# Moving the softplus polynomial, the gate projections and the turn of delta times u to other steps of a state-space stage

### What is the reference?

```python
xz = jnp.einsum('bld,ed->ble', x, inW)
xi, z = jnp.split(xz, 2, axis=-1)
xc = conv1d_causal_depthwise(xi, convW, 4 taps) + convB
u = silu(xc)
x_dbl = jnp.einsum('bld,ed->ble', u, xpW)
dt, Bm, Cm = jnp.split(x_dbl, [dt_rank, dt_rank + d_state], axis=-1)
delta = softplus(jnp.einsum('blr,dr->bld', dt, dtW) + dtB)
A = -jnp.exp(Alog)                         # d_inner 256, d_state 16

def step(h, ins):
    d_t, B_t, C_t, u_t = ins
    dA = jnp.exp(d_t[:, :, None] * A)
    h = h * dA + (d_t * u_t)[:, :, None] * B_t[:, None, :]
    y_t = jnp.einsum('bdn,bn->bd', h, C_t)
    return (h, y_t)

y = (y_scan + u * Dp) * silu(z)
out = jnp.einsum('bld,od->blo', y, outW)   # the two directions are averaged
```

### Which lines change?

The four steps of the softplus polynomial, issued one each behind scans 8, 9, 10 and 11 with `deltas` behind scan 12, are now issued as two behind scan 9, one behind scan 10, and one with `deltas` behind scan 11. GpSimd's product delta times u follows: it is issued ahead of product 12 instead of 13. Its turn by TensorE moves from steps 14 and 15 to steps 13 and 14, so that both turns are covered by the wait for all evacuated fills at step 15 (`copied`); the same wait at step 0 is dropped. The two gate projections (z) move from steps 8 and 13 to steps 14 and 15. No instruction is added or removed but that wait.

```diff
--- before.py
+++ after.py
@@ -1482,8 +1482,8 @@
 
 
 
-        AT_X, AT_SILU, AT_BC, AT_DELTA, AT_LOG, AT_CONV, AT_Z = 1, 3, 5, (6, 7), (8, 9, 10, 11, 12), (10, 12), (8, 13)
-        AT_DUT = (14, 15)
+        AT_X, AT_SILU, AT_BC, AT_DELTA, AT_LOG, AT_CONV, AT_Z = 1, 3, 5, (6, 7), (9, 10, 11), (10, 12), (14, 15)
+        AT_DUT = (13, 14)
         AT_GATE, AT_OUT, AT_TOTAL, AT_ROOT, AT_FINISH = 2, 4, 6, 7, 8
         LAG = 3
 
@@ -1690,7 +1690,7 @@
                     for s in range(S):
                         q = i * (2 * S) + d * S + s
                         if s + 1 < S or head:
-                            if s + 1 == S or (s == 0 and not (first and d == 0)):
+                            if s + 1 == S:
                                 copied(f)
                             b_rows(q + 1, d if s + 1 < S else nd, (s + 1) % S, (s + 1) % 2, spare=first and d == 0 and s == 0)
                         if s == AT_X and d == 0 and more:
@@ -1969,7 +1969,7 @@
 
             def log1p(steps, n, part):
 
-                for k in ((0,), (1,), (2,), (3,), ())[part]:
+                for k in ((0, 1), (2,), (3,))[part]:
                     dve.wait_ge(square_ready, n * len(LOG1P_PAIRS) + k + 1)
                     steps.then(nc.vector.scalar_tensor_tensor(out=poly[:], in0=square[:, k, :, :], scalar=LOG1P_PAIRS[k][1], in1=poly[:] if k else soft[:],
                                                               op0=ALU.add, op1=ALU.mult))
@@ -2025,7 +2025,7 @@
             HEAD = len(LOG1P_PAIRS)
             FIRST, per_loop = 2 * HEAD, 2 * HEAD + 2 * G
             steps = Steps(dve, dve_steps)
-            for part in range(len(AT_LOG)):
+            for part in range(3):
                 log1p(steps, 0, part)
             deltas(0)
             assert steps.n == HEAD
```

### Where does the old version spend its time?

How to read it: one execution, slowest core, us unless ns; L and a number is a source line. 1 busy time by engine, 2 the same in 40 slices (tenths; PEclk the granted TensorE clock), 3 DMA queues, 4 the chain that set the end, 5 groups by cost and what they waited for, 6 DMA issues and landing times. The chain is left out here.

```text
span 3085.6 us, 50804 instructions
## 1 busy us (share of the span) xinstructions
PE 2272.7 (74%) x20075; PEld 1438.8 (47%) x20075; DVE 2193.2 (71%) x3826; ACT 1553.5 (50%) x2527; POOL 1420.6 (46%) x1127
## 2 busy tenths in 40 slices
PE   4888766765677759989868998999999975552703
PEld 2555445543455535556534545545545543342303
DVE  4777555886677635555536889888889884888698
ACT  4888425553677742222226666665676652221460
POOL 5555243555322200000006988988988992322001
PEclk9999887887799989999989999999999997665856
DMA  1000000000000010000012222222222220000000
GB/s 40 1 2 2 9 30 18 16 17 5 1 2 1 2 47 1 1 1 1 1 33 70 87 74 70 87 74 70 87 73 70 83 70 28 18 14 8 0 0 28
DMA packets 109916, 95.52 MB, mean 31 GB/s; under 512 B 12256, under 2 KB 106352, under 8 KB 109552
## 3 DMA queue, kind: packets, MB, share of 16 engines
q1 hardware_dynamic: 109680, 92.26, 9.8%
HBM read 83.32 MB, written 2.62 MB: 28 GB/s over the span
## 5 line engine op out<-in xcount | busy, mean ns | idle before, releaser
L1939 POOL TENSOR_TENSOR mam_h<-mam_h,mam_c_all 128x1024 f32<-128x1024 f32 x256 | 658.8, 2591 | 88.9 <-DVE mam_h L2011 88.9
L2011 DVE TENSOR_TENSOR_SCAN mam_h<-mam_decay,mam_ps_b 128x1024 f32<-128x1024 f32 x256 | 574.6, 2275 | 98.2 <-PE mam_ps_b L1642 96.2
L1642 PEld LDWEIGHTS mam_ps_b<-mam_diag,mam_duT 64*128 64x128 f32 x4096 | 251.3, 190 | 219.1 <-DVE mam_h L2011 130.5
L1833 ACT ACTIVATE mam_decay<-mam_delta,mam_a_neg 128x508 f32<-128x508 f32 x512 | 331.3, 710 | 32.8 <-DVE mam_h L2011 28.6
L1642 PE MATMUL mam_ps_b<-mam_diag,mam_duT 64*128 64x128 f32 x4096 | 297.0, 287 | 54.8 <-DVE mam_h L2011 42.9
L1661 PE MATMUL mam_ps_y<-mam_h,all_ident 64*64 64x512 f32 x2048 | 255.8, 615 | 13.9 <-POOL mam_h L1939 13.9
L519 DVE TENSOR_REDUCE at_top<-at_ps_s 128x4 f32<-128x512 f32 x256 | 174.9, 683 | 121.0 <-PE at_ps_s L359 120.9
L1234 ACT ACTIVATE moe_silu<-moe_ps_g 128x512 f32<-128x512 f32 x144 | 86.0, 597 | 287.2 <-PE moe_ps_g L1181 261.0
L437 ACT COPY at_probT<-at_ps_t 128x512 f32<-128x512 f32 x256 | 145.1, 589 | 119.9 <-PE at_ps_t L344 119.7
L198 POOL TENSOR_TENSOR at_parts_rest<-at_qk,at_parts 128x256 f32<-128x256 f32 x64 | 42.9, 670 | 319.4 <-ACT at_parts L193 319.4
L1184 PE MATMUL moe_ps_u<-moe_ynT,moe_w_up 128*128 128x512 f32 x288 | 157.8, 631 | 36.0 <-DVE moe_hidden L1317 36.0
(11 more groups left out here) (348 smaller groups left out, 4940.0 us busy)
## 6 DMA issues: line engine op xcount, KB each, us to landing
mam_c_all<-mam_c_rows SPq DMA_DIRECT2D x256, 256.0 KB, 3.4
all_x_all<-in_x SPq DMA_DIRECT2D x8, 256.0 KB, 4.6
ret_xg<-all_x_all SPq DMA_DIRECT2D x32, 64.0 KB, 1.8
ret_ctx<-in_ctx SPq DMA_DIRECT2D x32, 64.0 KB, 2.0
mam_xg<-all_x_all SPq DMA_DIRECT2D x8, 256.0 KB, 4.1
xat_xg<-all_x_all SPq DMA_DIRECT2D x8, 256.0 KB, 2.4
xat_ctx<-in_ctx SPq DMA_DIRECT2D x8, 256.0 KB, 3.0
out<-qua_res SPq DMA_DIRECT2D x8, 256.0 KB, 2.3
```

The source lines that it names most:

```text
L1642: last = nc.tensor.matmul(ps_b[:, slot, odd, :, at // 2, x:x + HT], duT[r, d, s % DT, at, :], diag[r, chunk % SLOTS, at, :, :], start=True ...
L1833: last = nc.scalar.activation(decay[:, s % SLOTS, :, n, :, 1:T], src, ACT.Exp, scale=a_neg[:, d, s % DT, st:st + 1])
L1939: nc.gpsimd.tensor_tensor(flat(h[:, slot, :, :, :, :]), flat(h[:, slot, :, :, :, :]), flat(c_all[:, chunk, :, :, :, :]), ALU.mult).then_in ...
L2011: nc.vector.tensor_tensor_scan(row(h[:, s % H_SLOTS, :, :, :, :]), row(decay[:, s % SLOTS, :, :, :, :]), row(ps_b[:, s % 2, :, :, :, :]), ...
```

### What were the times without the change?

| | before |
|---|---|
| median of 3 runs | 3085.86 us |
| lowest to highest | 3084.18 to 3087.34 us |
| profiled execution, its own time | 3087.34 us |
| its span | 3085.6 us |
| PE, DVE busy over the span | 2272.7 us (74%), 2193.2 us (71%) |
| ACT, POOL busy over the span | 1553.5 us (50%), 1420.6 us (46%) |
| POOL, products of states by C (L1939) | 256 of mean 2591 ns |
| PE, DVE, ACT, POOL busy from 2100 to 2200 us of the span | 94.36, 84.57, 69.26, 88.85 us |
| DVE, scans (L2011) | 256 of mean 2275 ns |

### Did it help?

Run time went up by 0.93%.

| | before | changed |
|---|---|---|
| median of 5 runs | 3085.86 us | 3115.19 us |
| lowest to highest | 3084.18 to 3087.88 us | 3112.12 to 3117.36 us |
| ratio to before | | 1.0093, 95% interval 1.0079 to 1.0108 |
| span of the profiled execution | 3085.6 us | 3118.4 us |
| state-space stage, first scan to first GpSimd instruction of the next stage | 924.1 us | 952.1 us |

A forecast was written before the change was run, and what follows sets the result against it. GpSimd was taken to pace the state-space stage; about 0.6 and 1.9 us left per direction, over 7 and 8 directions, gave 4 + 15 = 19 us, taken as 17, for 3069 us, range 3050 to 3087.

The forecast's parts named there:

- Step 1: State-space stage: GpSimd sets the pace, waiting 3.48 us before product 9 for VectorE's scan, itself behind a 3.60 us wait for ScalarE.
- The row of 4.63 us: GpSimd's wait before the product of step 9 in the next direction, read beside 3.48 us in the one before.
- Step 2: Polynomial and delta on VectorE keep five instructions of 1.2 to 2.1 us; GpSimd gets 1.4 or 2.7 us ahead a direction.
- Step 3: Turn of the direction: a 1.13 us gate product moves ahead of the inputs of scans 0 and 1; about 0.8 us off.
- The slack of 0.6 us: The new direction's second scan was read to end near 2168.1 us, only 0.6 us before GpSimd wants it.
- The other side as it was put: Evacuation wait of step 15's gate plus 1.13 us stalls scans 0 and 1 over 2.5 us a direction: 3096 us; slower 0.14.

### Why was the prediction wrong?

**The main cause.** GpSimd paces the state-space stage; its work stayed the same (823 us) and it waited 28 us more. Two moves draw on one slack, the time by which a scan is done before GpSimd wants it behind the turn to the next direction, and together they overdraw it: the polynomial's move alone made the stage 7.4 us longer, the gates' move alone 3.3 us, the whole change 28.0 us. With the one gate of step 14 put back to step 8, the stage took 934.7 us instead of 952.1 us and the kernel 1.0045 of before instead of 1.0093. So the change costs 7.4 us by the polynomial, and nearly all the rest by that gate in the polynomial's new order.

The slack can be read in us from the start of GpSimd's delta times u: when GpSimd wants the second scan (scan 1) of the next direction, that is the end of product 0, and when that scan has ended, which is 3.5 us after TensorE begins the scan's input. The last column is GpSimd's wait behind the turn. A direction with the norm follows one without it and the other way round, hence two kinds of turn. But for before, the rows give the usual turns: a few of each trace are later, as in the kernel with the polynomial alone, where three turns of 15 have scan 1 done at 18.2 and a wait of 1.2, with the clock at 0.50 just ahead.

| kernel | scan 1 wanted at | scan 1 done at | wait measured |
|---|---|---|---|
| before, 12 turns of 15 | 13.7 | 11.7 | none |
| before, the three others | 13.7 | 12.8 to 13.2 | none |
| gates alone | 13.6 | 13.8 | 0.22 |
| polynomial alone, into the direction with the norm and out of it | 17.0 | 16.6 and 17.1 | none and 0.17 |
| changed, clock at 1.00 in step 13 | 17.0 | 17.6 or 18.0 | 0.7 or 1.10 |
| changed, clock at 0.50 in step 13 | 17.7 | 19.2 | 0.62 + 1.59 |
| changed, matmuls added, into the direction with the norm | 17.0 | 18.0 | 1.15 |
| changed, gate of step 14 put back, into the direction with the norm and out of it | 17.0 | 16.6 and 17.1 | none and 0.21 |

A turn of before with its slack of 2.0 us: scan 1 is the first of the two scans and ends at 2336.9 us; product 1 is the second of the two products and begins at 2338.8 us, with no pause behind product 0:

```profile
2334.60 4.46 DVE L2011 TENSOR_TENSOR_SCAN mam_h<-mam_decay,mam_ps_b 128x1024 f32<-128x1024 f32 x2 [1.71 <-PE mam_ps_b L1642]
...
2336.48 4.71 POOL L1939 TENSOR_TENSOR mam_h<-mam_h,mam_c_all 128x1024 f32<-128x1024 f32 x2
```

**Step 1, what bounds the stage: right for one kind of direction.** The prediction had GpSimd as the pace and VectorE's wait of 3.60 us for the squares as the cause of GpSimd's wait of 3.48 us before its state product of step 9. In the changed kernel that wait was 0.45 us. In the direction with the norm the wait before product 9 stayed at 3.00 us. The row of 4.63 us that the prediction read there was not the typical one: one norm direction had it, the others 2.99 to 3.00 us, and the 2.7 us to be saved in every such direction rested partly on it. What was gained there lies two products earlier, where GpSimd's wait behind the norm's first part went from 4.49 to 2.63 us.

**Step 2, the price of the polynomial: the step that failed.** It was priced as five instructions of 1.2 to 2.1 us that keep their length (up to 2.95 us already before), and the move as 1.4 us gained in 7 directions and 2.7 us in 8, some 31 us. Moved alone, the polynomial made the stage 7.4 us longer and the kernel 1.0037 of before (interval 1.0020 to 1.0054). The second of two steps behind one scan took 3.29 us and delta behind the last step 3.26 us. They do not run beside a GpSimd instruction but after it: with the GpSimd products of steps 9 and 11 cut to 8 elements, delta took 1.22 us. GpSimd got waits of 1.56 and 1.16 us a direction for it. So instead of 1.4 us gained, its waits in a direction without the norm fell by 0.3 us (3.7 to 3.4 us), and instead of 2.7 us gained, those in a direction with the norm grew by 0.8 us (7.7 to 8.5 us). Product 12 did become as short as forecast (2.36 instead of 3.34 us), but an expansion of B took 2.03 instead of 1.05 us in its place. The rows of before held the sign: a product beside a polynomial step took 3.25 us and one without 2.35 us, and the prediction used that only for product 12.

The Trainium skill says this of the memory ports (SBUF — State Buffer, "Who interferes with whom"): a VectorE instruction with two inputs in SBUF contends with a GpSimd instruction that reads SBUF, and the one that comes second is blocked for the whole of the first. The traces agree: in the changed kernel the step that began at 2210.51 us ended 1.1 us behind the product's end at 2212.71 us. With the four steps issued one each behind scans 9 to 12, the wait went beyond the first instruction: a step was held for 5.09 us. The scan, whose second input lies in PSUM, took 2275 ns in the mean before and after.

**Step 3, what is given back at the turn: right in kind, mis-sized.** 0.8 us a direction, 12 us in all, were taken off for the gate moved to step 14. Next to the polynomial alone the gates cost 20.6 us of the stage (931.5 to 952.1 us): GpSimd waits 0.7 to 1.1 us at one turn and 2.2 us at the other. With the gates alone moved, the group of two directions grew by 0.6 us, 0.3 us a direction, so there it was too much. The slack of 0.6 us was read from one of three untypical turns of before; in the other 12 of 15 it was 2.0 us. And it was kept as if the polynomial's move could only widen it. With the polynomial moved alone, GpSimd wants scan 1 3.3 us later after delta times u, which comes one product earlier, but the scan is done 4.9 to 5.4 us later: 0.4 us before it is wanted, or 0.1 us behind.

**Step 4, not seen at all: TensorE's clock.** With the gate gone from step 8 TensorE pauses 1.44 us ahead of the input of scan 12, and with delta longer 2.08 us ahead of the input of scan 14. In the changed kernel the granted clock was then 0.50 in step 13 of seven of the eight directions with these two pauses, the turn of delta times u took 1.96 instead of 1.09 us, and the sum 2.70 instead of 1.95 us; these are the turns with 2.2 us of waits. With three matmuls added in the long pause the clock stayed at 1.00 in that step, the group went from 119.2 to 118.1 us and the stage in its trace was 5.7 us shorter, though the added matmuls were themselves 0.7 us longer than the pause. The kernel's time (1.0082, interval 1.0052 to 1.0111) does not settle that size. The clock is the smaller part: with the matmuls added it was at 0.50 for 69 us of the stage, with both gates put back for 70 us, and the first stage is still 14.9 us the longer (946.4 and 931.5 us). The fall is not new as such: before the change the clock was at 0.50 for 52 us of the stage (84 us changed), and in three turns of before scan 1 was done 1.1 to 1.6 us later than in the others, each time with such a stretch in the 30 us ahead; the slack of 2.0 us took it up. That the clock caused that delay was not tested.

**The other side as it was put.** The prediction's way to a slower kernel was a stall of scans 0 and 1 at the turn by the moved gate, and its wait for evacuation. The stall is what happened. The wait for evacuation is not: it is 0.68 us for the gate as it was 0.69 us for delta times u before. What moved the scans is the 1.13 us of the gate product (scan 1 done 0.5 to 1.0 us later where the clock stayed at 1.00), in a chain that had no slack left.

**What stays open.** The parts do not add up by themselves: 7.4 us (polynomial) and 3.3 us (gates) leave 17.3 us of the 28.0 us to the two together; by the kernels' times, which scatter more, it is some 12 of 29 us. Putting the gate of step 14 back gives 17.4 us, but it removes most of the clock's falls in step 13 with it; how much of the 17 us is the clock is known only by the 5.7 us of the trace with added matmuls. No run put back the gate of step 15 alone, and none kept the old steps of the turn of delta times u, and the wait, with both gates and polynomial moved: their share is known to be nothing only with the gates at their old steps.

### What carries over to other kernels?

In a ring of engines a piece of work is free only while it fits into a slack, and the slack belongs to all pieces together: after each move it must be reckoned anew, from the time when the pacing engine wants its input and the time when that is done. Before VectorE instructions with two SBUF operands are moved or put back to back beside a busy GpSimd, look where GpSimd stands when each one starts, since here its length was its own 1.2 us plus what was left of GpSimd's instruction, or of a row of them. A row of one direction is no measure of all: the two that carried the forecast, a wait of 4.63 us and a slack of 0.6 us, each stood for the exception. And a wait that looks wasted (3.6 us here) may be what lets the other engine run dry, so that the step behind it is short (1.55 us, against 5.09 us for the same step without that wait); the runs suggest this but do not test it alone.

### What did the hardware show that was not expected?

A VectorE step with two SBUF operands can be held over several GpSimd instructions and not only to the end of the first. With the polynomial's steps issued one each behind scans 9 to 12, the first took 5.08 to 5.10 us in 5 directions instead of 1.20 us, over the rest of a product, a second product and an expansion. It is not always so: in the changed kernel the step that began at 2210.51 us ended at 2213.80 us, between a product (to 2212.71 us) and the expansion issued right behind it (to 2214.71 us). What decides between the two is not shown.

TensorE's clock fell after pauses of 1.45 and 2.08 us with 8 us of mostly dense work between them in 7 of 8 directions of the changed kernel. The pauses do not settle it. In the one direction left it stayed at 1.00 behind the same two (first rows); and with 0.19 us in place of the 1.45, it fell in 2 of 8 directions with both gates put back (second rows), and in 3 of 8 with one gate put back:

```profile
1750.55 1.16 PE L1642 MATMUL mam_ps_b<-mam_diag,mam_duT 64*128 64x128 f32 x16 [2.08 <-DVE mam_h L2011]
1751.64 1.09 PE L1625 MATMUL mam_ps_t<-all_ident,mam_du 128*64 128x128 f32 x16
```

```profile
1869.94 1.85 PE L1642 MATMUL mam_ps_b<-mam_diag,mam_duT 64*128 64x128 f32 x16 [2.08 <-DVE mam_h L2011]
1871.72 1.97 PE L1625 MATMUL mam_ps_t<-all_ident,mam_du 128*64 128x128 f32 x16
```
